# A two-layer graph block: layer 2's rows normalised in PSUM by VectorE, in the iteration of their gather

### What is the reference?

```python
def layer(h, params):
    u = einsum('bid,bjd->bij', h, h) / D ** 0.5
    delta = softmax(u, axis=-1) * adjacency_matrix
    attn = delta / (sum(delta, axis=-1, keepdims=True) + 1e-10)
    hl, hs, hr = h @ wl.T + b_l, h @ ws.T + b_s, h @ wr.T + b_r
    ctx = (attn * upper) @ hl + diag(attn)[..., None] * hs + (attn * lower) @ hr
    o = (ctx - ctx.mean(-1)) / sqrt(ctx.var(-1) + 1e-12) * g + beta
    return relu(o)

z = x + layer(layer(x, params1), params2)
out = (z - z.mean(-1)) / sqrt(z.var(-1) + 1e-5)
```

### What does the change do?

Three things change. The variance plus scaled epsilon (`veps`) is computed with one tensor input and a per-row scalar, where it had two tensor inputs; for the output norm it has a constant epsilon and an instruction of its own. Layer 2's summed rows are written back into `p_gather2` in PSUM; VectorE subtracts the mean and multiplies by the gain there, later multiplies by the inverse deviation and adds the shift, and takes the maximum with zero and adds the residual into `y`, with the moments of `y` behind it, all in the iteration of the gather. GpSimd keeps only the power for layer 2, and does power and bias of the output norm in two instructions ahead of those of layer 1. ScalarE no longer applies layer 2's norm. TensorE's gather of layer 2 waits for `y` of the graph before.

```diff
+        ctx_rows = [gathered[:], p_gather[1][:, 0:D]]
...
                 done(pe, s_side_lo[k], b)
                 done(pe, s_proj_lo[k], b)
+                if k == 1:
+
+                    done(pe, s_y, b - 1)
...
-            def normalise_rows(k, b, slot, b_y, slot_y):
-
-
-                layer, final = b is not None, b_y is not None
-                if layer:
-
-                    done(dve, s_gather[k], b)
-                    done(dve, s_diag[k], b)
-                    if k == 1:
-
-                        done(dve, s_normed[k], b - 1)
-                    nc.vector.scalar_tensor_tensor(
-                        out=gathered[k][:], in0=proj[k][:, SELF, :], scalar=col(rows[k], slot, DIAG),
-                        in1=p_gather[k][:, 0:D], op0=ALU.mult, op1=ALU.add).then_inc(s_whole[k], 1)
-                if final:
-                    done(dve, s_shifted, b_y)
-                    moved(dve, s_xn, b_y, slot_y)
-
-                    done(dve, s_o, b_y - 1)
-                    nc.vector.scalar_tensor_tensor(out=y[:], in0=shifted[:], scalar=0.0,
-                                                   in1=xn[:, slot_y, :], op0=ALU.max,
-                                                   op1=ALU.add).then_inc(s_y, 1)
-                if layer:
-                    done(dve, s_whole[k], b)
-                    nc.vector.bn_stats(stats6[k][:, LAYER], gathered[k][:]).then_inc(s_stats[k], 1)
-                if final:
-                    done(dve, s_y, b_y)
-                    nc.vector.bn_stats(stats6[k][:, FINAL], y[:]).then_inc(s_y_stats, 1)
-                if layer:
-                    done_apart(dve, s_stats[k], b)
-                    nc.vector.bn_aggr(moments[k][:, LAYER], stats6[k][:, LAYER]).then_inc(s_moments[k], 1)
-                if final:
-                    done_apart(dve, s_y_stats, b_y)
-                    nc.vector.bn_aggr(moments[k][:, FINAL], stats6[k][:, FINAL]).then_inc(s_y_moments, 1)
-                which = slice(FINAL if not layer else LAYER, FINAL + 1 if final else LAYER + 1)
-                last = s_y_only if not layer else s_veps[k]
-                if layer:
-                    done(dve, s_moments[k], b)
-                    done(dve, s_denom2[k], b)
-                if final:
-                    done(dve, s_y_moments, b_y)
+            def row_moments(k, b, slot):
+
+                done(dve, s_gather[k], b)
+                done(dve, s_diag[k], b)
                 nc.vector.scalar_tensor_tensor(
-                    out=veps[k][:, which], in0=eps_units[k][:, slot, which], scalar=GNN_EPS,
-                    in1=moments[k][:, which, 1], op0=ALU.mult, op1=ALU.add)
-                nc.vector.tensor_scalar(neg_mean[k][:, which], moments[k][:, which, 0], -1.0, None,
-                                        ALU.mult).then_inc(last, 1)
+                    out=ctx_rows[k], in0=proj[k][:, SELF, :], scalar=col(rows[k], slot, DIAG),
+                    in1=p_gather[k][:, 0:D], op0=ALU.mult, op1=ALU.add).then_inc(s_whole[k], 1)
+                done(dve, s_whole[k], b)
+                nc.vector.bn_stats(stats6[:, k], ctx_rows[k]).then_inc(s_stats[k], 1)
+                done_apart(dve, s_stats[k], b)
+                nc.vector.bn_aggr(moments[:, k], stats6[:, k]).then_inc(s_moments[k], 1)
+
+            def row_variance(k, b, slot):
+
+                done(dve, s_moments[k], b)
+                done(dve, s_denom2[k], b)
+                return nc.vector.tensor_scalar(veps[:, k:k + 1], eps_units[k][:, slot:slot + 1], GNN_EPS,
+                                               moments[:, k, 1:2], ALU.mult, ALU.add)
+
+            def normalise_layer1(i, q):
+                row_moments(0, i - 1, q)
+                row_variance(0, i - 1, q)
+                nc.vector.tensor_scalar(neg_mean[:, 0:1], moments[:, 0, 0:1], -1.0, None,
+                                        ALU.mult).then_inc(s_veps[0], 1)
+
+            def centre_layer2(i, q):
+                row_moments(1, i - 3, q)
+                row_variance(1, i - 3, q).then_inc(s_veps[1], 1)
+                if isinstance(i, int) and i == 3:
+
+                    dve.wait_ge(s_const, 64)
+                nc.vector.scalar_tensor_tensor(out=ctx_rows[1], in0=ctx_rows[1], scalar=moments[:, 1, 0:1],
+                                               in1=gain2[:], op0=ALU.subtract,
+                                               op1=ALU.mult).then_inc(s_scaled, 1)
+
+            def output_rows(i, q):
+                b = i - 3
+                done(dve, s_rstd[1], b)
+                done(dve, s_scaled, b)
+                nc.vector.scalar_tensor_tensor(out=ctx_rows[1], in0=ctx_rows[1], scalar=rstd[:, 1:2],
+                                               in1=shift2[:], op0=ALU.mult, op1=ALU.add).then_inc(s_shifted, 1)
+                done(dve, s_shifted, b)
+                moved(dve, s_xn, b, q)
+
+                done(dve, s_o, b - 1)
+                nc.vector.scalar_tensor_tensor(out=y[:], in0=ctx_rows[1], scalar=0.0,
+                                               in1=xn[:, q, :], op0=ALU.max,
+                                               op1=ALU.add).then_inc(s_y, 1)
+                done(dve, s_y, b)
+                nc.vector.bn_stats(stats6[:, 2], y[:]).then_inc(s_y_stats, 1)
+                done_apart(dve, s_y_stats, b)
+                nc.vector.bn_aggr(moments[:, 2], stats6[:, 2]).then_inc(s_y_moments, 1)
+                done(dve, s_y_moments, b)
+                nc.vector.tensor_scalar(veps[:, 2:3], moments[:, 2, 1:2], OUT_EPS, None, ALU.add)
+                nc.vector.tensor_scalar(neg_mean[:, 2:3], moments[:, 2, 0:1], -1.0, None,
+                                        ALU.mult).then_inc(s_y_veps, 1)
...
             def iteration(i, p):
                 q = 1 - p
-                if after_last_graph(i):
-                    normalise_rows(1, i - 3, q, None, 0)
-                if live(i, i - 1) or live(i, i - 4):
-                    normalise_rows(0, i - 1 if live(i, i - 1) else None, q,
-                                   i - 4 if live(i, i - 4) else None, p)
+                if live(i, i - 1):
+                    normalise_layer1(i, q)
...
-                if live(i, i - 3) and not last_graph(i) and not after_last_graph(i):
-                    normalise_rows(1, i - 3, q, None, 0)
-                if after_last_graph(i):
-                    gain_and_shift(nc.vector, dve, i - 3)
+                if live(i, i - 3) and not last_graph(i):
+                    centre_layer2(i, q)
...
                 if last_graph(i):
-                    normalise_rows(1, i - 3, q, None, 0)
+                    centre_layer2(i, q)
...
                 if live(i, i + 1):
                     mask(0, i + 1, q)
+                if live(i, i - 3):
+                    output_rows(i, q)
...
-            def normalise(k, b, count, which, rows_in, rows_out, s_rows):
-
-                done(act, count, b)
-                nc.scalar.activation(rows_out, rows_in, ACT.Identity, bias=nbias[k][:, which:which + 1],
-                                     scale=rstd[k][:, which:which + 1]).then_inc(s_rows, 1)
+            def normalise(which, rows_in, rows_out, s_rows):
+                nc.scalar.activation(rows_out, rows_in, ACT.Identity, bias=nbias[:, which:which + 1],
+                                     scale=rstd[:, which:which + 1]).then_inc(s_rows, 1)
+
+            def finish(i, p):
+                moved(act, s_out, i - 6, p)
+                done(act, s_y_nbias, i - 4)
+                normalise(2, y[:], o[:, p, :], s_o)
...
-            def deviation(k, b, which, s_v, s_r, s_n):
-
-                done(pool, s_v, b)
-                nc.gpsimd.tensor_tensor(rstd[k][:, which], veps[k][:, which], neg_half[:, which],
-                                        ALU.pow).then_inc(s_r, 1)
-                done(pool, s_r, b)
-                nc.gpsimd.tensor_tensor(nbias[k][:, which], neg_mean[k][:, which], rstd[k][:, which],
-                                        ALU.mult).then_inc(s_n, 1)
+            def reciprocal_root(which):
+                return nc.gpsimd.tensor_tensor(rstd[:, which:which + 1], veps[:, which:which + 1], neg_half[:],
+                                               ALU.pow)
+
+            def negative_bias(which):
+                return nc.gpsimd.tensor_tensor(nbias[:, which:which + 1], neg_mean[:, which:which + 1],
+                                               rstd[:, which:which + 1], ALU.mult)
+
+            def deviation_layer1(b):
+                done(pool, s_veps[0], b)
+                reciprocal_root(0).then_inc(s_rstd[0], 1)
+                done(pool, s_rstd[0], b)
+                negative_bias(0).then_inc(s_nbias, 1)
+
+            def deviation_layer2(b):
+                done(pool, s_veps[1], b)
+                reciprocal_root(1).then_inc(s_rstd[1], 1)
+
+            def deviation_output(b):
+                done(pool, s_y_veps, b)
+                reciprocal_root(2).then_inc(s_y_rstd, 1)
```

(64 more changed lines are left out.)

### Where does the old version spend its time?

The page is one execution under the profiler, slowest core; times in us unless marked ns, Lnnn a source line. Parts: engine busy times, 40 slices in busy tenths (PEclk is TensorE's granted clock), DMA queues, the critical chain, the costliest instruction groups (busy, mean ns, idle before and its releaser), DMA issues.

```text
span 1751.1 us, 34427 instructions
## 1 busy us (share of the span) xinstructions
PE 1700.1 (97%) x10112; PEld 1649.2 (94%) x10112; DVE 1549.8 (89%) x4122; ACT 960.6 (55%) x2310; POOL 1383.5 (79%) x1930
## 2 busy tenths in 40 slices
PE   7999999999999999999999999999999999999995
PEld 7999999999999999999999999999999999999995
DVE  6888988888988898888889888989898989888996
ACT  5555555555555555555555555555555555555553
POOL 3787888887888778887888787888788887888885
PEclk9999999999999999999999999999999999999997
DMA  4121111111111111121112111211111111111111
GB/s 162 46 60 49 55 52 57 51 54 54 55 55 49 56 53 55 49 60 49 55 49 60 49 55 50 60 51 54 54 56 53 52 57 53 55 49 59 50 45 38
DMA packets 93904, 97.62 MB, mean 56 GB/s; under 512 B 10688, under 2 KB 92864, under 8 KB 93888
## 3 DMA queue, kind: packets, MB, share of 16 engines
q1 hardware_dynamic: 93888, 97.43, 18.2%
HBM read 72.22 MB, written 25.17 MB: 56 GB/s over the span
## 4 chain that ended last, share of the span: by engine, by line
DVE 38%; POOL 29%; issue 21%; ACT 9%; PE 2%; DVEq 1%; POOLq 1%; DMA 0%; ACTq 0%; SPq 0%
DVE veps L453 13%; POOL rstd L688 9%; DVE y L431 7%; POOL shifted L228 7%; POOL scaled L224 7%; DVE stats L436 7%; ACT normed L602 5%; ACT p_score L585 3%; DVE gathered L423 3%; POOL nbias L691 3%; DVE moments L442 2%; DVE neg_mean L456 2%; PE p_proj L322 2%; DVE moments L445 1%; POOL attnT_split L682 1%
## 5 line engine op out<-in xcount | busy, mean ns | idle before, releaser
L322 PE MATMUL p_proj<-w,hT_layer 128*128 128x384 f32 x6912 | 1409.2, 345 | 0.6 <-DVE w L500 0.6
L322 PEld LDWEIGHTS p_proj<-w,hT_layer 128*128 128x128 f32 x6912 | 1155.6, 189 | 9.3 <-DVE w L500 1.0
L602 ACT ACTIVATE normed<-gathered,nbias,rstd 128x384 f32<-128x384 f32 x256 | 181.4, 709 | 722.1 <-POOL nbias L691 722.1
L218 POOL TENSOR_TENSOR proj_split<-proj,proj_split 128x768 fp32r<-128x768 f32 x252 | 464.1, 1842 | 5.3 <-issue 5.3
L453 DVE SCALAR_TENSOR_TENSOR veps<-eps_units,moments 128x1 f32<-128x1 f32 (+1 forms) x259 | 330.6, 1276 | 21.4
L377 PE MATMUL p_gather<-proj_split,attnT_split 128*128 128x384 f32 x1536 | 310.9, 337 | 9.0 <-DVE proj_split L218 3.5
L682 POOL TENSOR_TENSOR attnT_split<-attnT,attnT_split 128x256 fp32r<-128x256 f32 x256 | 189.8, 741 | 126.5 <-DVE rows L485 123.1
L377 PEld LDWEIGHTS p_gather<-proj_split,attnT_split 128*128 128x128 f32 x1536 | 271.8, 189 | 9.6 <-issue 7.3
L466 DVE TENSOR_TENSOR proj<-p_proj,bias_all 128x768 f32<-128x768 f32 x256 | 241.5, 943 | 4.6 <-PE p_proj L322 4.6
L316 PE MATMUL p_score<-hT_layer 128*128 128x256 f32 x768 | 216.0, 283 | 5.0 <-POOL hT_layer L707 5.0
L596 ACT ACTIVATE proj_split<-proj 128x768 fp32r<-128x768 f32 x256 | 212.7, 831 | 0.0
(11 more groups left out here) (47 smaller groups left out, 1630.8 us busy)
## 6 DMA issues: line engine op xcount, KB each, us to landing
xt_raw<-xT SPq DMA_DIRECT2D x128, 192.0 KB, 2.4
xn<-x SPq DMA_DIRECT2D x128, 192.0 KB, 2.5
out<-o SPq DMA_DIRECT2D x128, 192.0 KB, 1.9
adj_layer<-adj SPq DMA_DIRECT2D x256, 64.0 KB, 1.9
w_raw<-WT SPq DMA_DIRECT2D x6, 576.0 KB, 7.5
bias_all<-bias SPq DMA_DIRECT2D x2, 576.0 KB, 9.1
gain<-gain_row SPq DMA_DIRECT2D x1, 192.0 KB, 9.5
shift<-shift_row SPq DMA_DIRECT2D x1, 192.0 KB, 10.6
```

The costliest lines, as they stand in the source:

```text
L218: op.tensor_tensor(proj_split[k][:, LO], proj[k][:, UP:LOW + 1, :], proj_split[k][:, HI].bitcast(F32), ALU.subtract).then_inc(s_proj_lo[k], 1)
L322: return nc.tensor.matmul(p_proj[:, which, 0:D], hT[k][:, slot, st, c, :], w[:, k, which, mv, c, :], start=(n == 0), stop=(n == 8))
L602: nc.scalar.activation(rows_out, rows_in, ACT.Identity, bias=nbias[k][:, which:which + 1], scale=rstd[k][:, which:which + 1]).then_inc(s_r ...
```

### How long did it take before?

| what | value |
|---|---|
| time, median of 3 runs | 1752.2 us (1751.63 to 1754.78) |
| span of the profiled execution | 1751.1 us, 34427 instructions |
| TensorE busy | 1700.1 us (97%) |
| TensorE busy between 50 and 1700 us (1650 us), sum of five stretches | 1626.8 us |
| TensorE weight loads busy | 1649.2 us (94%) |
| VectorE busy | 1549.8 us (89%) |
| GpSimd busy | 1383.5 us (79%) |
| ScalarE busy | 960.6 us (55%) |
| granted TensorE clock between 50 and 1700 us | 1.00 of full |

### Did it help?

New time over old: 0.9696, so faster.

The changed kernel takes 1699.3 us (median of 4 runs, 1698.5 to 1700.8), the kernel before 1752.9 us beside it. The ratio is 0.9696, with a 95% interval of 0.9682 to 0.9709: 53.6 us less.

A forecast was written before the change was run, and what follows sets the result against it. The prediction took TensorE to bound the kernel, with only 23 us to win. From 1752.2 us it took 11 us of TensorE's wait and 1 us in the tail, giving 1740 us, with a range of 1727 to 1762 us.

The forecast's parts named there:

- TensorE bounds the kernel, and only 23 us can be won: Between 50 and 1700 us TensorE was taken as busy for 1626.8 of 1650 us, leaving only 23 us to win.
- 19.4 us are one wait, at the transposes of layer 1's normalised rows: On TensorE, 19.4 of the 23 us were claimed to be the transposes waiting for ScalarE's normalised rows of layer 1.
- Layer 1's rows come 0.3 to 0.5 us earlier, which is worth 11 us: ScalarE's normalised rows of layer 1 were expected 0.3 to 0.5 us earlier, taking 11 us off TensorE's wait.
- The variance gets short and GpSimd's passes go: VectorE's layer 2 `veps` falls from 1634 to 141 ns; GpSimd loses two 1.02 us passes, starting low parts up to 0.9 us sooner.
- If the one-input variance waited as the old one did, the kernel would be slower: Rival: one-input `veps` still waits for GpSimd, VectorE delays transposes about 0.3 us per iteration, about 1790 us; slower had chance 0.22.
- The residual ahead of layer 1's sums costs something, and the tail gives back 1 us: On VectorE, residual and moments, about 2.3 us, precede layer 1's sums; in the tail, shorter final chain saves about 1 us.

### Why the prediction had the direction right and the size wrong

**The main cause.** Before the change a ring of work through GpSimd, VectorE and ScalarE (a chain in which each step waits for the one before, and the last leads into the first of the next iteration) set the period of an iteration, 13.41 us, and GpSimd's gain and shift passes of layer 2, 1.02 us each, were links of it. The change took them off GpSimd, the ring became shorter than TensorE's own 12.97 us, and TensorE took over. The kernel before with only these two passes left out ran in 1699.6 us, against 1699.3 us for the change and 1752.9 us before. As the change does the passes on VectorE, it also needs its one-input variance: with two inputs put back it took 1765.8 us.

The ring can be read in the chain of waits of the kernel before, one turn of it (the longest pieces, start and duration, leaving out some):

```profile
890.85 0.60 ACT normed L602
...
891.77 0.49 ACT p_score L585 x2
...
892.59 0.54 DVE gathered L423
893.14 0.57 DVE stats L436
...
894.02 1.72 DVE veps L453
...
895.89 0.55 POOL rstd L688
...
897.51 1.03 POOL scaled L224
898.62 1.02 POOL shifted L228
899.66 1.08 DVE y L431
900.74 0.47 DVE stats L436
...
902.09 0.19 DVE veps L453
...
902.88 0.17 DVE neg_mean L456
903.11 0.71 POOL rstd L688
903.90 0.20 POOL nbias L691
904.13 0.57 ACT normed L602
```

ScalarE normalises layer 1 and, next in its order, makes the exponentials of layer 2; the mask and layer 2's sums follow on VectorE, then layer 2's power on GpSimd, its norm on ScalarE (896.73 us), and gain and shift on GpSimd, then the residual, whose moments stand ahead of layer 1's variance, and that leads through layer 1's power to ScalarE's next norm, 904.13 - 890.85 = 13.28 us later. (Turns of 13.3 us alternate with some of 13.5 and 13.6, with a mean of 13.41.) No matmul is in it.

**"TensorE bounds the kernel, and only 23 us can be won."** This step failed, and it capped the forecast. It took the busy time of matmuls, 98.6% of the steady part, for the engine's load. Matmuls are pipelined, and the end of one under way covered most of each wait. The weight loads were busy for only 1531.6 of 1600 us there, and 60.5 of the missing 68.5 us were one wait. After the change the matmuls were busy for all of 1550 us and the weight loads for 99.1%. The Trainium skill, Perfetto Trace Analysis, section Identifying the Most-Contended Engine, calls matmul busy time a poor measure of how near a kernel is to its limit, and asks for the share of the peak that the matmuls reach and for the busy share of weight loads. This case's trace agrees on the second: 4.3% idle weight loads against 1.4% idle matmuls, and a gain of 3.0%.

**"19.4 us are one wait, at the transposes of layer 1's normalised rows."** The place was right and the size was not: it was 63.0 us by the weight loads over the whole span. Nor was the wait the cause. With transposes that no longer waited for those rows, the kernel before took 1752.8 us, the same time, and TensorE waited 47.3 us for GpSimd's low input instead. The profile's page had said whose time it was, with TensorE in 2% of the chain that ended last.

**"Layer 1's rows come 0.3 to 0.5 us earlier, which is worth 11 us."** The iteration became 0.43 us shorter, which lies in this range, but in part by luck: 0.43 us is what lay between the ring's 13.41 us and TensorE's 12.97, where kernels with differently shortened rings stop too (1699.6 and 1698.2 us). The price was mis-sized: 0.43 us in each of the 119 steady iterations is 52 us, while the forecast drew its 11 us from 59 waits of a mean of 0.33 us.

**"The variance gets short and GpSimd's passes go."** Both happened (1634 to 214 ns; 252 us less work on GpSimd), and each alone is worth much in the kernel before: 53.7 us for the passes left out, 32 us for the one-input variance, 55.0 us for both without anything else of the change. What is shortened past TensorE's 12.97 us brings nothing.

**"If the one-input variance waited as the old one did, the kernel would be slower."** That rival did not occur, but its direction was right, and its 1790 us too high. With the variance's two inputs put back the changed kernel took 1765.8 us, and with its rows in SBUF 1805.5 us. So the gain can be had without the one-input form and the place in PSUM (1699.6 us with the passes left out), but the two added VectorE passes need both in order not to lose it. The Trainium skill, SBUF — State Buffer, section Who interferes with whom, says that a VectorE instruction with two SBUF inputs contends with a GpSimd instruction that reads SBUF, and one with at most one SBUF input doesn't, outside the modes that use both ports. The trace agrees for the row passes, with 1963 ns for centring in SBUF and 617 ns in PSUM.

**"The residual ahead of layer 1's sums costs something, and the tail gives back 1 us."** The first cost next to nothing in the time: with gain and shift left out, the one-input variance, and the residual left among layer 1's moments, it was 1698.2 us. It does take room. In the changed kernel layer 1's power starts 1.13 us behind GpSimd's low parts (903.61 and 902.48 us), where it was 0.17 us before, and in eight iterations between 708 and 802 us the rows were ready 0.06 to 0.50 us before TensorE loaded them, against 0.32 to 0.84 us in that other kernel. How much of this is the residual and how much the two added passes stays open. The tail gave nothing back. From the last transpose of the attention to the end it took 17.1 us before and 17.3 us after: the last gather now waits 4.3 us for `y` of the graph before, where it waited 2.9 us for low parts, and then ran for 2.26 us at a granted clock of 0.50 (1.2 GHz) where it had taken 1.37 us at 0.87.

### What carries over to other kernels?

Before an engine is called the bound, read who is in the chain that ended last, and for TensorE read the waits and busy time of the weight loads, not of the matmuls. A wait of the busiest engine that sits in every iteration may only show that a ring of other engines is slower; taking the wait away tests it, and the links of the ring, not the wait, are what to shorten. Before moving work from GpSimd to VectorE, count its SBUF inputs there: the row passes and the residual with both inputs in SBUF cost 106 us here, 1805.5 against 1699.3 us with one of them in PSUM.

### What did the runs show of the hardware?

A one-input instruction isn't safe by being one-input. In the kernel before with the one-input variance, the negated mean of two elements per partition was stretched while GpSimd made low parts, and that of one element was not (busy us, mean ns):

```profile
L456 DVE TENSOR_SCALAR neg_mean<-moments 128x2 f32<-128x2 f32 x125 | 84.8, 678 | 0.0
L456 DVE TENSOR_SCALAR neg_mean<-moments 128x1 f32<-128x1 f32 x134 | 19.2, 144 | 0.0
```

In the timeline of that kernel the first ran 0.85 us from 900.45 us and ended with GpSimd's pass (899.43 + 1.84 = 901.27 us); the second ran 0.14 us at 905.85 us, in the midst of a pass. The changed kernel has only one-element forms, all of 141 to 154 ns. The Trainium skill, VectorE: DVE Perf Modes, section Mode 2×_2P — use both read ports for one tensor, has a mode in which both read ports stream halves of one tensor; the difference between two elements and one agrees with that, though no run here names the mode.

GpSimd is held in its turn: its sum of 128x1 for the denominator took 0.27 us alone and 0.56 us beside the residual with two SBUF inputs, a mean of 413 ns before and 266 ns after the change. With layer 2's rows in SBUF its low sides of 128x256 took 1.05 us beside VectorE's row pass and 0.74 us alone.
